# Last image by tiles: softmax rows spread by TensorE, a held tile taken out by ScalarE, and one store per image

**Profile.** The page is one execution under the profiler, slowest core; times in us unless marked ns, Lnnn a source line. Parts: engine busy times, 40 slices in busy tenths (PEclk is TensorE's granted clock), DMA queues, the critical chain, the costliest instruction groups (busy, mean ns, idle before and its releaser), DMA issues.

```text
span 875.4 us, 14196 instructions
## 1 busy us (share of the span) xinstructions
PE 855.1 (98%) x4298; PEld 682.2 (78%) x4298; DVE 746.8 (85%) x1377; ACT 528.0 (60%) x676; POOL 225.5 (26%) x101
## 2 busy tenths in 40 slices
PE   6799999999999999999999999999999999999996
PEld 6577787777787777787777787777787777787785
DVE  7598888898888898888889888898888889888767
ACT  3575556676555676555676555677555677555631
POOL 1321233321233331233331133331133331133300
PEclk9899999999999999999999999999999999999999
DMA  7316655446655445665445665545664545664424
GB/s 279 113 42 220 225 167 192 149 178 215 224 185 192 144 176 201 224 198 179 155 170 196 224 204 173 164 171 187 224 218 159 176 160 187 222 224 153 132 74 165
DMA packets 54996, 158.47 MB, mean 181 GB/s; under 512 B 21442, under 2 KB 25794, under 8 KB 51010
## 3 DMA queue, kind: packets, MB, share of 16 engines
q1 hardware_dynamic: 46192, 155.48, 51.9%
q10 hardware_dynamic: 8786, 2.77, 1.3%
HBM read 105.70 MB, written 52.53 MB: 181 GB/s over the span
## 4 chain that ended last, share of the span: by engine, by line
PE 93%; DVE 3%; DMA 2%; issue 1%; ACT 1%; SPq 0%; DVEq 0%; ACTq 0%
PE acc L498 87%; PE scores L579 5%; DMA PIB<-pi 1%; DMA bias<-in_L_conv_out_b 1%; DVE WS L769 1%; DVE stats L656 0%; PE acc L481 0%; DVE XL L714 0%; DVE UL L841 0%; DMA pi<-PIT 0%; DVE WV L812 0%; DVE W2L L630 0%; DVE W1L L630 0%; ACT WV L408 0%; DVE XN L706 0%
## 5 line engine op out<-in xcount | busy, mean ns | idle before, releaser
L349 POOL TENSOR_TENSOR XL<-XN,XH 128x1024 fp32r<-128x1024 f32 x93 | 222.5, 2409 | 589.8 <-ACT XH L427 589.8
L399 ACT ACTIVATE WS<-acc 128x1024 f32<-128x1024 f32 x96 | 97.9, 1020 | 227.4 <-PE acc L498 213.2
L498 PE MATMUL acc<-XH,W1H 128*128 128x512 f32 x576 | 179.1, 392 | 3.9 <-ACT XH L427 3.7
L498 PE MATMUL acc<-UH,W2H 128*128 128x512 f32 x576 | 178.1, 390 | 2.6 <-ACT UH L389 2.5
L498 PE MATMUL acc<-XH,W1L 128*128 128x512 f32 x576 | 178.4, 391 | 0.0
L498 PE MATMUL acc<-UH,W2L 128*128 128x512 f32 x576 | 177.8, 390 | 0.0
L849 DVE SCALAR_TENSOR_TENSOR X<-acc,bias,X 128x1024 f32<-128x1024 f32 x95 | 118.8, 1276 | 38.0 <-PE acc L498 38.0
L498 PE MATMUL acc<-UL,W2H 128*128 128x512 f32 x576 | 149.9, 396 | 0.0
L769 DVE CUSTOM_DVE_ANT_0 WS<-PIB,WS 128x1024 f32<-128x1024 f32 x96 | 117.3, 1223 | 36.5 <-DMA PIB<-pi 35.8
L498 PE MATMUL acc<-XL,W1H 128*128 128x512 f32 x576 | 147.2, 391 | 0.2 <-DVE XL L714 0.2
L389 ACT ACTIVATE UH<-WV 128x1024 fp32r<-128x1024 f32 x96 | 98.1, 1054 | 78.3 <-DVE WV L795 61.2
(11 more groups left out here) (84 smaller groups left out, 439.9 us busy)
## 6 DMA issues: line engine op xcount, KB each, us to landing
PIB<-pi SPq DMA_DIRECT2D x96, 528.0 KB, 6.1
out_y<-X SPq DMA_DIRECT2D x95, 512.0 KB, 7.4
X<-in_x SPq DMA_DIRECT2D x31, 1536.0 KB, 6.3
gathered<-stats_rows ACTq DMA_DIRECT2D x30, 72.0 KB, 6.7
pi<-PIT SPq DMA_DIRECT2D x96, 16.5 KB
X<-in_x SPq DMA_DIRECT2D x3, 512.0 KB, 4.6
WV<-in_L_conv_qkv_w SPq DMA_DIRECT2D x1, 576.0 KB, 6.7
WS<-in_L_conv_out_w SPq DMA_DIRECT2D x1, 576.0 KB, 7.6
```

Source lines behind the costliest of these rows:

```text
L349: pool.tensor_tensor(XL[:, t, :], XN[:, t, :], XH[:, t, :].bitcast(F32), ALU.subtract).then_inc(xl_done, 1)
L399: act.activation(square_tile(i, t), acc[:, t, :], ACT.Square, accum_out=sumsq[:, t:t + 1]).then_inc(squared, 1)
L498: last = pe.matmul(out[:, h * BANK:(h + 1) * BANK], w[:, k, m * P:(m + 1) * P], r[:, k, h * BANK:(h + 1) * BANK], start=(n == 0 and k == 0 ...
```

**Starting point.**

| | us |
|---|---|
| time, median of 3 runs | 877.57 (877.54 to 877.68) |
| profiled execution, its own time | 877.32 |
| its span in the profile | 875.4 |
| PE busy | 855.1 (98%) |
| DVE busy | 746.8 (85%) |
| ACT busy | 528.0 (60%) |
| POOL busy | 225.5 (26%) |

**Reference program.**

```python
v  = group_norm(x, 32 groups)                      # (1024, 384) per image
w  = (v @ qkv_w.T) split in 12 heads of 32         # h, n, d
s  = sum_d (w / max(|w| over n, 1e-12))**2
Pi = softmax(s * temp, over heads)                 # h, n
Pi_n = Pi / (sum_n Pi + 1e-8)
attn = 1 / (1 + sum_n Pi_n * w*w)                  # h, d
out  = -(w * Pi) * attn
y = x + (out @ out_w.T + out_b)
```

**Patch.** For the last image, the softmax values of tile 0's four heads are also written to SBUF (`pi_heads`), and summed over the eight blocks (`pi_part`). ScalarE repeats each of them 32 times along the free axis into XN, which holds nothing live by then. TensorE transposes the eight blocks into PSUM (`spread_ps`, the two banks that were `scores` and `small`), which gives the softmax rows spread over the partitions, and a product with a column of ones gives their total. Both are put inside the second product of image 30. VectorE does `attend_last` of tile 0 from PSUM within step 31, between the `finish` of tiles 0 and 1 of image 30; tiles 1 and 2 go by DRAM as before. Tile 2 of image 30's result is copied from the accumulator to XN by ScalarE, ahead of UH, and added to x by VectorE later (`finish_held`). The 15 idle turns ahead of the last product are gone. Every other image is stored with one transfer of 1.5 MB in place of three of 0.5 MB.

```diff
@@ -149,6 +149,8 @@
+        pi_heads = sb("pi_heads", [P, BLOCKS, HPT])
+        pi_part = sb("pi_part", [P, HPT])
...
@@ -159,11 +161,12 @@
         pi_dram = nc.dram_tensor("pi", [HEADS, BLOCKS * QUADS * (QUAD + 1)], F32).ap()
 
         acc = pb("acc", [P, T, N])
-        scores = pb("scores", [P, BANK])
+        spread_ps = pb("spread_ps", [P, 2, BANK])
+        scores = spread_ps[:, 1]
         ST = scores[:, N // QUADS:2 * N // QUADS].rearrange("p (b h) -> p b h", h=QUAD)
         EX = scores[:, 0:BLOCKS * HEADS].rearrange("p (b h) -> p b h", h=HEADS)
         PI = scores[:, P:P + HEADS * BLOCKS].rearrange("p (h b) -> p h b", h=HEADS)
-        small = pb("small", [P, BANK])
+        small = spread_ps[:, 0]
         temp_ps = scores[:, C:C + HEADS]
...
@@ -219,11 +228,26 @@
 
             return not isinstance(j.number, int) or 0 <= j.number < B
 
-        def weighed(j, t):
-
-            if has(j) and not has(j + 1):
-                return j.counts(U_STEPS, t * LAST_WEIGHED + LAST_WEIGHED)
-            return j.counts(U_STEPS, ATTENDED + t + 1)
+        wide_heads, wide_part = XN[:, 1, :], XN[:, 2, 0:P]
+
+        def by_tiles(j):
+
+            return has(j) and not has(j + 1)
+
+        def scale_of(t):
+
+            return dots[:, 3, t:t + 1]
+
+        def wait_weighed(eng, j, t):
+
+            if by_tiles(j):
+                eng.wait_ge(tile_step, TILE_STEPS * (t + 1))
+            else:
+                eng.wait_ge(u_step, j.counts(U_STEPS, ATTENDED + t + 1))
...
 
@@ -287,15 +311,15 @@
             for j in range(1, SLOTS):
                 load(Image(j, j))
 
-            def store(j, t):
+            def store(j):
                 if has(j):
-                    sp.wait_ge(y_done, j.counts(T, t + 1))
-                    sp.dma_start(j.of(y_img)[:, t * N:(t + 1) * N], x_tile(j, t)).then_inc(y_stored, 16)
-
-            def store_half(j, t, h):
-
-                sp.wait_ge(y_done, j.counts(T, t + h + 1))
-                columns = slice(t * N + h * BANK, t * N + (h + 1) * BANK)
+                    sp.wait_ge(y_done, j.counts(T, T))
+                    sp.dma_start(j.of(y_img), X[:, j.slot, :]).then_inc(y_stored, 16)
+
+            def store_part(j, begin, end, finished):
+
+                sp.wait_ge(y_done, j.counts(T, finished))
+                columns = slice(begin, end)
                 sp.dma_start(j.of(y_img)[:, columns], X[:, j.slot, columns]).then_inc(y_stored, 16)
 
             def spread_pi(j):
@@ -304,30 +328,32 @@
 
 
                     sp.wait_ge(sm_step, j.counts(SM_STEPS, SM_STEPS))
-                    for t in range(T):
+                    tiles = range(1 if by_tiles(j) else 0, T)
+                    for t in tiles:
                         rows = pi_dram[t * HPT:(t + 1) * HPT].rearrange("h (b q n) -> q (h b) n", b=BLOCKS, q=QUADS)
                         sp.dma_start(rows, PIT[:, t, :]).then_inc(pi_written[t], 16)
-                    for t in range(T):
+                    for t in tiles:
                         sp.wait_ge(pi_written[t], j.counts(16, 16))
                         heads = pi_dram[t * HPT:(t + 1) * HPT].unsqueeze(0)\
                             .to_broadcast([D, HPT, BLOCKS * QUADS * (QUAD + 1)])
                         sp.dma_start(PIB[:, t].rearrange("p b n -> p (b n)"), heads).then_inc(pi_spread[t], 16)
 
             def step(i):
-                store(i - 2, 2)
+                store(i - 2)
                 if has(i - 2) and has(i + 2):
-                    sp.wait_ge(y_stored, (i - 2).counts(T * 16, T * 16))
+                    sp.wait_ge(y_stored, (i - 2).counts(16, 16))
                     load(i + 2)
                 spread_pi(i)
-                store(i - 1, 0)
-                store(i - 1, 1)
 
...
             pipeline(sp, step, 0, B)
+            last = Image(B - 1, B - 1)
+            for t in range(T - 1):
+                store_part(last, t * N, (t + 1) * N, t + 1)
             for h in range(HALVES):
-                store_half(Image(B - 1, B - 1), T - 1, h)
-            sp.wait_ge(y_stored, (B * T + HALVES - 1) * 16)
+                store_part(last, (T - 1) * N + h * BANK, (T - 1) * N + (h + 1) * BANK, T + h)
+            sp.wait_ge(y_stored, (B - 1 + T - 1 + HALVES) * 16)
 
         @block.gpsimd
         def _(pool):
@@ -457,7 +483,16 @@
             weights_higher(range(T))
             step(FIRST - 1)
             weights_higher(range(T, 2 * T))
-            pipeline(act, step, 0, B)
+            pipeline(act, step, 0, B - 1)
+            act.wait_ge(heads_kept, 2)
+            act.wait_ge(xl_done, B * T)
+            act.activation(wide_heads.rearrange("p (b d h) -> p b d h", b=BLOCKS, d=D),
+                           pi_heads[:].unsqueeze(2).to_broadcast([P, BLOCKS, D, HPT]), ACT.Copy).then_inc(heads_widened, 1)
+            act.activation(wide_part.rearrange("p (d h) -> p d h", d=D),
+                           pi_part[:].unsqueeze(1).to_broadcast([P, D, HPT]), ACT.Copy).then_inc(heads_widened, 1)
+            act.wait_ge(m2_done, (B - 1) * T)
+            act.activation(XN[:, 0, :], acc[:, T - 1, :], ACT.Identity, bias=bias[:, T - 1:T]).then_inc(tile_held, 1)
+            step(Image(B, B))
 
         @block.tensor
         def _(pe):
@@ -550,11 +585,12 @@
 
             def last_product(j):
 
-                idle_turns(small[:, P:2 * P], IDLE_TURNS[3])
                 for k in range(T):
                     pe.wait_ge(uh_done, j.counts(T, k + 1))
                     for t in range(T):
-                        if k == 0:
+                        if k == 0 and t == T - 1:
+                            pe.wait_ge(tile_held, 1)
+                        elif k == 0:
                             acc_left(j - 1, t)
                         for n in (0, 1):
                             term(acc[:, t, :], t, (W2H, W2L), (UH, UL), n, k)
@@ -580,16 +616,33 @@
                                          block_q, start=(t == 0), stop=(t == T - 1))
                 last.then_inc(scores_done, 1)
 
+            def spread_heads():
+
+                pe.wait_ge(heads_widened, 1)
+                pe.wait_ge(sm_step, B * SM_STEPS)
+                for b in range(BLOCKS):
+                    last = pe.transpose(spread_ps[:].rearrange("p k n -> p (k n)")[:, b * P:(b + 1) * P],
+                                        wide_heads[:, b * P:(b + 1) * P], identity[:])
+                last.then_inc(rows_spread, 1)
+
+            def spread_totals():
+
+                pe.wait_ge(heads_widened, 2)
+                pe.wait_ge(y_done, (B - 2) * T + 1)
+                pe.matmul(acc[:, 0, 0:1], wide_part, ones[:, 0:1],
+                          start=True, stop=True).then_inc(totals_spread, 1)
+
             def step(i):
                 if not has(i) and has(i - 1):
                     last_product(i - 1)
                     return
+                late = by_tiles(i)
                 first_product(i, 0)
                 first_product(i, 1)
                 first_product(i, 2)
                 second_product(i - 1, 0, {(2, 0): lambda: head_sums(i)})
 
-                second_product(i - 1, 1, {})
+                second_product(i - 1, 1, {(1, 2): spread_heads, (2, 1): spread_totals} if late else {})
                 second_product(i - 1, 2, {})
 
 
@@ -751,14 +804,16 @@
                 link(dve.reciprocal(srec[:], ssum[:]))
                 link(dve.tensor_tensor(PI.rearrange("p h b -> p b h"), EX,
                                        srec[:].unsqueeze(2).to_broadcast([P, BLOCKS, HEADS]), ALU.mult))
+                if by_tiles(j):
+                    dve.tensor_tensor(pi_heads[:], EX[:, :, 0:HPT],
+                                      srec[:].unsqueeze(2).to_broadcast([P, BLOCKS, HPT]), ALU.mult).then_inc(heads_kept, 1)
+                    dve.wait_ge(heads_kept, 1)
+                    dve.tensor_reduce(pi_part[:], pi_heads[:].rearrange("p b h -> p h b"), AX_X, ALU.add).then_inc(heads_kept, 1)
                 if j.follows(1):
                     for t in range(T):
                         dve.wait_ge(pi_written[t], j.counts(16))
                 link(dve.transpose(PIT[:, :, 0:QUAD], scores[:, P:P + HEADS * BLOCKS]))
                 link(dve.tensor_reduce(PIT[:, :, QUAD], PIT[:, :, 0:QUAD], AX_X, ALU.add), follows=False)
...
@@ -797,20 +852,38 @@
 
             def attend_last(j, t):
 
-                total, dot_t, both, inverse = pi_tot[:, t:t + 1], dots[:, 0, t:t + 1], dots[:, 1, t:t + 1], dots[:, 2, t:t + 1]
-                base = j.counts(U_STEPS, t * LAST_WEIGHED)
-                dot(j, t)
-                dve.tensor_reduce(total, PIB[:, t, :, QUAD], AX_X, ALU.add).then_inc(u_step, 1)
-                dve.wait_ge(u_step, base + 2)
-                dve.scalar_tensor_tensor(both, total, SUM_FLOOR, dot_t, ALU.add, ALU.add).then_inc(u_step, 1)
-                dve.wait_ge(u_step, base + 3)
-                dve.reciprocal(inverse, both).then_inc(u_step, 1)
-                dve.wait_ge(u_step, base + 4)
```

(63 more changed lines are left out.)

**Effect.** About level: a run takes 0.29% less time than it did.

The changed kernel takes 875.24 us (median of 7 runs, 873.91 to 875.56) against 877.57 us before (877.11 to 878.12). The ratio is 0.9971 with a 95% interval of 0.9960 to 0.9982: 2.3 us, or 0.3%, faster. The profiled execution took 875.56 us, with a span of 873.6 us. Beside it stood one of the kernel before with 877.32 us and a span of 875.4 us.

The account below looks back on a forecast made before the run. TensorE sets the pace mid-run; at the end a chain through VectorE's attention and ScalarE's UH does. Gain 4.4 us less 2.35 us on TensorE leaves some 2.0, less 0.2 for stores: net 1.8 us, 875.8 us, range 874.8 to 877.3.

Parts of the forecast that it names:

- the mechanism at the end of the run: Last image: tile 0's attention moves into TensorE's work on image 30; last product's low part ends its wait 4.4 us earlier.
- the price on TensorE: Within image 30's second product: transposes, stall and totals' product together cost TensorE 2.35 us.
- eight transposes: Within image 30's second product: they start 0.2 us apart and cost TensorE about 1.9 us.
- a stall: Before the transposes: the wide copy ends near 846.05 us, TensorE arrives at 845.8, so it waits 0.25 us.
- the totals' product: On TensorE for the last image's tile 0: adds about 0.2 us.
- a delay of the last stores: End of run: image 30's single store, at about 865 to 869 us, may hold the last stores up by 0.2 us.
- single stores change nothing in mid-run: Other images: whole store starts later, but the load behind has slack and the queue was full anyway; no change of pace.
- The rival of the prediction: Each image: load lands 3 us late, TensorE waits perhaps 0.8 us in 28 images, time near 898 us; slower: 0.08.
- its copy: Ahead of the last product: ScalarE's copy of the held tile, about 1.0 us, precedes UH of 1.06 us, together 2.1 us.

**Why the prediction was right, and by what errors it was so.**

The prediction was 875.8 us, with 874.8 to 877.3 as its range. The changed kernel took 875.24 us, against 877.57 before. The sign held, and so did the mechanism at the end of the run, with the 4.4 us put on it. But two terms of the sum were wrong in opposite directions: the price on TensorE was 1.0 us too high, and a loss of clock that costs 1.6 us where it comes was missing. That the time fell inside the range with both of them wrong is in part luck.

**The main cause of the gain.** VectorE's attention of the last image's first tile moves to where TensorE is still busy with the image before. In the kernel before, 14.85 us passed from the end of image 30's second product to the low part of the last product (851.89 to 866.74 us). 8.3 us of that are TensorE's own high parts, and the other 6.5 us are time in which it had no product to do, as it waited for VectorE's attention and ScalarE's UH. In the changed kernel at full clock it was 10.45 us (852.62 to 863.07), of which 2.1 us are ScalarE's copy of the held tile and UH, and 8.3 us TensorE's own work without a wait. The prediction had 4.4 us for this, and 4.4 us was measured where the clock was full. With single parts alone the split is seen. With the spreading but without the held tile the kernel took 874.79 us, 2.2 us under the kernel before: 3.2 us less from image 30's product end to the last product's end (15.9 against 19.1 us), less the 1.3 us that TensorE pays, and 0.3 us that were there at the head sums of the last image already. That is as much as the whole change gained. With the held tile but without the spreading, and with the idle turns, it was 0.7 us: TensorE was done 1.8 us sooner after image 30's product (17.3 against 19.1), and 1.2 us of that was lost again behind the late store of image 30.

**The price on TensorE was taken too high.** The prediction put 2.35 us on eight transposes, a stall and the totals' product. Measured from the start of the head sums to the end of image 30's product, it was 1.3 us (11.3 us before, 12.6 us after). The transposes took 1.07 us of the chain, not 1.9, since they start 0.11 us apart. The prediction read 0.2 us from the weight transposes at the start of the run, and there TensorE ran at half pace. Idle turns of one form show it: they start 0.23 us apart there and 0.11 us apart at the end of the run. ScalarE's wide copy began at 844.56 us, before the softmax was through, and the stall was 0.15 us, not 0.25. The totals' product took 0.12 us of the chain, where 0.2 us was put on it.

**The clock was not foreseen.** The prediction followed TensorE's work at full pace through the last product. The change takes out the 15 idle turns and leaves TensorE idle for 2.15 us ahead of it. In the profiled execution the granted clock was 0.55 in the next 3.8 us, which cost 1.6 us. With 8 idle turns in the gap the kernel took 873.26 us, 3.7 us under its kernel before, and with 4 turns 873.52 us, 3.6 us under. The changed kernel, run again beside the latter, was 2.0 us under. The loss does not come in every execution: one trace of the same program shows 1.00 and a time of 873.64 us. By the times it comes in most, 11 of 17 at 875.0 to 875.6 us, but only two of them were traced. What decides between the two for the same gap is not shown. The kernel before has a gap of 2.27 us as well. It ran at full clock in one trace, and at a lower clock in the trace of a version of it with single stores. The Trainium skill, page "TensorE: Matmul & The Clock Gate", section "Part 1: The HAM clock gate (the "warmup" mystery)", says that the clock is either half or full and that it is activity that releases it. These traces agree with both: matmul pairs 0.85 or 0.45 us apart, and no drop where the gap was filled. With both terms put right, and without the 0.2 us for a delay of the last stores that did not come, the sum for an execution that loses the clock is 4.4 - 1.3 - 1.6 = 1.5 us. The traced one was 1.8 us shorter in span than the kernel before (873.6 against 875.4), and the missing 0.3 us were there at the head sums of the last image already (840.33 against 840.61). The medians lie 2.3 and 2.0 us apart. What is left between these and 1.8 us is not traced to a cause; it is less than the spread of the kernel before alone (877.11 to 878.12 us).

**The stores.** That single stores change nothing in mid-run held as far as the times tell: the kernel before with single stores alone took 877.27 us against 876.96, a ratio of 1.0 (0.9991 to 1.001), although VectorE's wait for PIB fell from 35.8 to 5.4 us. The 0.2 us of delay that the prediction took for the last stores did not come: from the last product's end to the span's end it is 4.4 us before and after. The mechanism is real, though. Without the spreading, image 30's store was issued at 865.15 us, 2.9 us later than in the changed kernel, the last image's parts of 512 KB took 4.0 us to land in place of 2.6, and that tail took 5.6 us. The rival of the prediction, a load of x that lands late in every image, did not occur: the load was issued at 494.13 us and the statistics on it started at 501.89 without a wait.

**The held tile.** The prediction counted its copy, about 1.0 us, ahead of UH, and asked no further. Without it the kernel was 2.2 us under the kernel before, which is where the changed kernel stands (2.3 and 2.0 us). Its copy puts UH 1.0 us later and makes the gap 2.15 us long in place of 1.2, and where the clock falls behind that gap, its worth is gone. At full clock it is worth 1.2 us: from image 30's product end to the last product's end it took 14.7 us with it, in the execution that kept the clock and in both kernels with turns in the gap, against 15.9 us without it. The medians say about the same, 3.6 or 3.7 us under the kernel before with the gap filled against 2.2.

**What to carry to other kernels.**

Where the engine that sets the pace waits at the end of a run for a chain on another engine, paying 1.3 us on it earlier bought 4.4 us later here, where the clock stayed full: sum both in one chain, from its last full stretch to its next. When such a change removes filler work, check what gap it leaves ahead of dense matmuls, and look at the granted clock of the stretch behind the gap; filling half of it was worth 1.6 us by the medians here (873.52 against 875.10 us). Read the cost of a TensorE operation from a stretch where the same form runs at the pace of the place where it will stand.

**What the runs showed of the hardware.**

A gap of 2.15 us on TensorE lowered its clock in one trace and left it in another of the same program, while gaps of 1.2 to 1.4 us left it at 1.00 in two traces. A gap of 2.28 us lowered it in the kernel before with single stores, and one of 2.27 us left it in the kernel before itself. The times of the 17 executions of the changed kernel, 11 near 875.2 us and 4 near 873.8 with two between them, fit a loss of 1.6 us that comes in most executions; two of them were traced. Nearer the start, where TensorE waits often, the clock was 0.57 between 36 and 44 us in the traces of the kernel before and of the changed one.

In the first 16 us of the run the granted clock is given as 1.00, and yet the operations run at half the pace of later: idle turns start 0.23 us apart there and 0.11 us apart at the end. The first record of the clock in the trace of the kernel before is at 16.2 us, so the 1.00 ahead of it is not a measured clock. The instructions of two lines, the idle turns at both ends of the kernel before (duration in ns, min/median/max, first and last start us):

```profile
L481 PE MATMUL small<-ones x30: 273/275/276, 851.7 to 855.0; 128*128 128x128 f32 x30
...
L481 PE MATMUL acc<-ones x20: 391/421/582, 7.0 to 16.0; 128*128 128x128 f32 x20
```

And the transposes within image 30's product in the changed kernel, in the same columns, where the weight transposes at the start of the run have 422 ns and start 0.21 us apart:

```profile
L624 PE MATMUL spread_ps<-identity,XN x8: 272/272/328, 845.7 to 846.5; 128*128 128x128 f32 x8
```

For a bf16 transpose of 128x128 within a kernel the Trainium skill, page "TensorE: Matmul & The Clock Gate", section "Part 4: PE-mode transpose", states about 275 ns. The 272 ns of the float32 transposes here are close to it; what counts on the chain is the 0.11 us between starts.

VectorE read the softmax rows from PSUM as fast as from SBUF: in the changed kernel's last image its dot took 1.23 us and its weighing 1.28 us from either.
